# Gate products over 128 columns and the ids' product over 256 in three mixtures of experts

## The chip, the cores and the metric

One Trainium2 chip, one NeuronCore of it. The metric is the device time of one execution in microseconds (us), for seed 0 inputs. The launch puts the whole network into one program.

## The reference, cut to what matters

The network has eight layers on 1354 tokens of width 256: four graph layers and four others. Three of the others are mixtures of experts (16, 8 and 8 experts, two per token). The last of them:

```python
gate_logits = xf @ gate_w.T
weights, indices = jax.lax.top_k(gate_logits, TOP_K)
weights = jax.nn.softmax(weights, axis=-1)
combine = jnp.zeros((N, E), dtype=xf.dtype).at[jnp.arange(N)[:, None], indices].add(weights)
out = jnp.zeros_like(xf)
for e in range(E):
    h = jax.nn.silu(xf @ w1[e].T) * (xf @ w3[e].T)
    y = h @ w2[e].T
    out = out + combine[:, e:e + 1] * y
```

The first has a bias per gate, relu in place of the gated silu, a softmax over all 16 experts and a layer norm at its end; the second has hidden width 1024.

## The kernel before

Tokens lie in 11 tiles of 128 rows (the last has 74). `mixture` is called three times. It sends each token to a row of a slot, a slot being 128 rows that belong to one expert: 37 slots in the first mixture, 29 in the second and third. A mixture has a front, which computes the routing, and then a loop over the slots.

The front, in the order of its engines' own queues:

- TensorE transposes a tile of x (`turn`, L1660, two transposes into a PSUM bank), ScalarE copies it to SBUF (L1764), and TensorE multiplies it by the gates (`score`, L1668, two float32 matmuls into `plog`). The loop runs two tiles ahead with the transposes. The stationary operand of a score is the tile's 128x128 block and the moving one the gate matrix `wg`, E columns wide (16 or 8). A float32 matmul leaves two records in the profile, a transpose one.
- VectorE waits for 6 scored tiles and then for all 11 (`SCORES`, L1879), scales the logits, and finds the two best experts of each token. TensorE counts tokens per expert (L1679 to L1683). VectorE works out each token's slot and row, and builds `token_col` (L1947) and the two halves of `in_row` (L1951), in float32r.
- TensorE has `hold(14)` here: 28 records of identity times identity into a bank that nobody reads. Then `per_slot` (L1690, L1700) makes 22 products with `in_row` as the stationary operand and W = S + 1 columns of `token_col` as the moving one (38 or 30), 11 for each half, summed in `pid`: the ids. VectorE turns `pid` into `ids` (L1964), and GpSimd fetches four slots' rows by them with indirect DMAs (L2098), for which the normalised rows must be stored too (ScalarE L1769 and its DMAs L1772).
- Behind the ids' product TensorE has `hold(18)`, 36 records, then the transposes of the first slot's rows (L1709) and the first expert product (`go_up`, L1723). ScalarE and VectorE copy the expert's weights meanwhile (L1640, L1820, L2037), as soon as the table of experts is ready (L1962), and ScalarE copies the turned rows (L1785).
- The weights in the order of SyncE's queue: expert 0, zeros and x into the accumulator in DRAM, then expert 1.

The gate matrices of all three mixtures are made once, in `start_stage`: raw gates less their column mean (L273). Engines meet at semaphores; the order on each engine is the order of the code.

Of the kernel before, what the change touches and what calls it, by code (L numbers as in the profile page):

```python
# [6 lines left out]
F32R = mybir.dt.float32r  # L7
# [6 lines left out]
P = 128  # L14
N = 1354
NT = -(-N // P)
TAIL = N - (NT - 1) * P
NP = NT * P
D = 256
DC = D // P  # L20
# [6 lines left out]
EXPERTS = (16, 8, 8)  # L27
# [54 lines left out]
class Shared:  # L82


    def __init__(self, sb):
        self.x, self.stats = sb("x", [P, NT, D]), sb("stats", [P, NT, 6])
        self.ident, self.ones, self.zeros = sb("ident", [P, P]), sb("ones", [P, P]), sb("zeros", [P, D])
        self.iota = sb("iota", [P, P])
        self.past_end = sb("past_end", [P, NT])
        self.ones_r, self.before_less = sb("ones_r", [P, P], F32R), sb("before_less", [P, P], F32R)  # L90
        self.carry = sb("carry", [P, max(EXPERTS), NT])
        self.token_base, self.spare_row = sb("token_base", [P, NT]), sb("spare_row", [P, 1])
        self.gates = [sb(f"gates{n}", [P, DC, E]) for n, E in enumerate(EXPERTS)]
        self.gate_bias = sb("gate_bias", [P, EXPERTS[0]])


# [77 lines left out]
class Stage:  # L174
# [16 lines left out]
    def sb(self, name, shape, dt=F32):  # L191
        return self.ctx.enter_context(self.nc.sbuf_tensor(f"{self.name}_{name}", shape, dt))
# [15 lines left out]
def start_stage(nc, g, d, held):  # L208

    with Stage(nc, "start") as st:  # L210
# [2 lines left out]
        before = st.sb("before", [P, P])  # L213
        raw = [st.sb(f"raw{n}", [P, DC, E]) for n, E in enumerate(EXPERTS)]
        sums = st.banks("sums", 1)
        loaded, made, filled, gates_in, summed = (st.sem(x) for x in ("loaded", "made", "filled", "gates_in", "summed"))
        x_in = [st.sem(f"x_in{b}") for b in range(len(GROUPS))]
        block = st.block()

# [40 lines left out]
        @block.vector  # L260
        def _(dve):
            dve.memset(g.zeros[:, :], 0.0).then_inc(made, 1)
            dve.memset(g.ones[:, :], 1.0).then_inc(made, 1)
            dve.memset(g.carry[:, :, :], 1.0).then_inc(made, 1)
            dve.wait_ge(made, 3)
            dve.memset(g.carry[:, :, 0], 0.0).then_inc(made, 1)
            dve.tensor_copy(g.ones_r[:, :], g.ones[:, :]).then_inc(made, 1)
            dve.wait_ge(filled, 8)
            dve.tensor_copy(g.before_less[:, :], before[:, :]).then_inc(made, 1)

            dve.wait_ge(summed, 1)
            for n, E in enumerate(EXPERTS):
                dve.scalar_tensor_tensor(g.gates[n][:, :, :], each(sums[:, n * P:n * P + E], DC), -1.0 / D,  # L273
                                         raw[n][:, :, :], ALU.mult, ALU.add).then_inc(made, 1)
            for b, (k0, k1) in enumerate(GROUPS):
                dve.wait_ge(x_in[b], 16)
                for i in range(k0, k1):
                    dve.bn_stats(g.stats[:, i, :], g.x[:, i, :]).then_inc(made, 1)
            dve.wait_ge(made, 9 + NT)


def inverse_root(dve, rstd, variance, root, asked, ready, step):
# [521 lines left out]
def each(ap, n):  # L804

    return ap.unsqueeze(1).to_broadcast([ap.shape[0], n, ap.shape[1]])
# [665 lines left out]
def mixture(nc, g, d, n, gated, over_all, known=False, result=None):  # L1472


    E, H, S = EXPERTS[n], HIDDEN[n], SLOTS[n]
    U = 2 * H if gated else H
    KH = H // P
    W = S + 1
# [5 lines left out]
    with Stage(nc, f"mix{n}") as st:  # L1484
# [6 lines left out]
        xtb = [st.sb(f"xtb{b}", [P, DC, P]) for b in range(3)]  # L1491
        wg = g.gates[n]
# [14 lines left out]
        slot_i, row_i, col_i = (st.sb(x, [P, 2, NT], I32) for x in ("slot_i", "row_i", "col_i"))  # L1507
        in_col = st.sb("in_col", [P, 2 * NT, W])
        in_row = st.sb("in_row", [P, 2, NT, P], F32R)
        token_col = st.sb("token_col", [P, 2 * NT, W], F32R)  # L1510
        share_col = st.sb("share_col", [P, 2, 2 * NT, W], F32R)
        share, share_low = st.sb("share", [P, 2, NT]), st.sb("share_low", [P, 2, NT])
        share_high = st.sb("share_high", [P, 2, NT], F32R)
# [20 lines left out]
        plog = [st.banks(f"plog{b}", 1) for b in range(2)]  # L1534
# [19 lines left out]
        BACK = [(0, 3), (3, 6), (6, 9), (9, NT)]  # L1554
        reloaded = [st.sem(f"reloaded{b}") for b in range(len(BACK))]
        params_in, offset_added, joined = (st.sem(x) for x in ("params_in", "offset_added", "joined"))
        written = st.sem("written")
        SCORES = [(0, 6), (6, NT)]
        block = st.block()

# [93 lines left out]
        def _(pe):  # L1654
# [8 lines left out]
            def score(a):  # L1663
                part = int(a >= SCORES[1][0])
                at_col = (a - SCORES[part][0]) * E
                pe.wait_ge(xt_ready, a + 1)
                for c in range(DC):
                    ins = pe.matmul(plog[part][:, at_col:at_col + E], xtb[a % 3][:, c, :], wg[:, c, :],  # L1668
                                    start=(c == 0), stop=(c == DC - 1))
                ins.then_inc(scored, 1)  # L1670

# [11 lines left out]
                      start=False, stop=True).then_inc(ranked, 1)  # L1683

            def per_slot(out, moving, count, begun):
                for k in range(2):
                    pe.wait_ge(*begun[k])
                    for i in range(NT):
                        m = rows_of(i)
                        ins = pe.matmul(out, in_row[0:m, k, i, :], moving(m, k * NT + i),  # L1690
                                        start=(k == 0 and i == 0), stop=(k == 1 and i == NT - 1))
                ins.then_inc(count, 1)
# [4 lines left out]
                    pe.matmul(pup[1][0][:, 0:P], g.ident[:, :], g.ident[:, :], start=True, stop=True)  # L1697

            hold(14)
            per_slot(pid[:, 0:W], lambda m, ki: token_col[0:m, ki, :], ids_found, [(spread, 1), (spread, 2)])  # L1700

            hold(18)

# [149 lines left out]
        def _(dve):  # L1853
# [8 lines left out]
            def inverse_root():  # L1862
# [8 lines left out]
                then(dve.tensor_scalar(sq, sq, -0.5, 1.5, ALU.mult, ALU.add))  # L1871
                then(dve.tensor_tensor(rstd[:, :], half_, sq, ALU.mult))

            take_stats(dve, stats, g.x, mv, stats_done, known)
            inverse_root()
            dve.scalar_tensor_tensor(nudge[:, :], mv[:, :, 0], -1.0, rstd[:, :], ALU.mult, ALU.mult).then_inc(rstd_ready, 1)
# [387 lines left out]
```

## Time and profile before

| | us |
|---|---|
| median of 3 runs | 2007.47 |
| lowest and highest | 2005.85, 2011.32 |
| the profiled execution, its own time | 2012.09 |
| its span in the profile | 2010.3 |
| TensorE busy | 1778.3 (88%) |
| VectorE busy | 1413.0 (70%) |
| ScalarE busy | 1095.4 (54%) |
| GpSimd busy | 574.2 (29%) |

The profile is of one execution. PE is TensorE's matmuls, PEld its weight loads, DVE is VectorE, ACT ScalarE, POOL GpSimd. PEclk is the TensorE clock that was granted, as a share of 2.4 GHz; it has two levels, 1.0 and 0.5 (1.2 GHz), and a value between them is a mean over a stretch with both. A matmul's record begins when it begins to stream and ends when its result is out, so records overlap, and their spacing, not their duration, is what one of them costs.

### The profile page before, as it was taken

What the parts mean: (1) busy time and instruction counts of PE and PEld (TensorE: products, weight loads), DVE (VectorE), ACT (ScalarE), POOL (GpSimd) and SP (SyncE); (2) the same over time, 40 slices, a digit from 0 to 9 for tenths busy, and PEclk for the clock granted to TensorE, in tenths of its full rate; (3) what the DMA queues carried; (4) which work ended last, traced back from release to release, by engine and by line L of the source; (5) the groups of instructions that cost most, each with busy time, mean ns of one, the idle gap of its engine ahead of it and who ended that gap; (6) DMA issues with size and microseconds to landing.
All of it is one profiled execution on the core that took longest, in us unless ns stands there. A gap on an engine that the chain in (4) does not pass through costs nothing. (4 is left out here: it accounts for less than half of the span.)

```text
span 2010.3 us, 38830 instructions
## 1 busy us (share of the span) xinstructions
PE 1778.3 (88%) x13118; PEld 1668.0 (83%) x13118; DVE 1413.0 (70%) x2651; ACT 1095.4 (54%) x1821; POOL 574.2 (29%) x363
## 2 busy tenths in 40 slices
PE   7899798999992947999999989999996788599997
PEld 4797698999992925899999979999994578599997
DVE  5564665788886665999999975555554399656664
ACT  2333333888881324677777755666663244357674
POOL 0110310444531000233323103444420065035552
PEclk9899897999996969899999978999997799699999
DMA  1220224577522301000000042435112111424432
GB/s 56 87 90 0 87 72 160 148 233 245 151 31 71 130 31 48 18 16 30 15 29 16 13 179 80 151 107 151 25 17 53 49 64 52 157 80 128 128 80 47
DMA packets 54523, 167.26 MB, mean 83 GB/s; under 512 B 7296, under 2 KB 34304, under 8 KB 46944
## 3 DMA queue, kind: packets, MB, share of 16 engines
q1 hardware_dynamic: 30416, 134.94, 19.1%
q0 software_dynamic: 18240, 24.92, 7.1%
q10 hardware_dynamic: 5776, 6.24, 0.9%
q8 instruction: 52, 0.85, 0.2%
q14 instruction: 39, 0.32, 0.1%
HBM read 144.18 MB, written 23.28 MB: 83 GB/s over the span
## 5 line engine op out<-in xcount | busy, mean ns | idle before, releaser
L1723 PE MATMUL mix_pup<-mix_rows_t,mix_up 128*128 128x128 f32 x4432 | 512.4, 276 | 2.8 <-ACT mix_rows_t L1785 2.8
L1723 PEld LDWEIGHTS mix_pup<-mix_rows_t,mix_up 128*128 128x128 f32 x4432 | 504.7, 192 | 4.2 <-ACT mix_rows_t L1785 4.2
L2037 DVE TENSOR_TENSOR mix_down<-mix_w_down,mix_down 128x2048 fp32r<-128x2048 f32 (+1 forms) x95 | 202.3, 2129 | 161.5 <-ACT mix_down L1820 160.3
L2107 POOL DMA_INDIRECT slot_out<-mix_y,mix_ids x95 | 155.7, 1639 | 403.1 <-ACT mix_y L1794 272.3
L2098 POOL DMA_INDIRECT mix_rows<-slot_rows,mix_ids x95 | 206.3, 2171 | 225.4 <-DVE mix_ids L1964 178.2
L77 PE MATMUL mix_pout<-mix_down,mix_h_t 128*128 128x256 f32 x702 | 206.1, 294 | 2.7 <-ACT mix_y L1794 1.5
L79 PE MATMUL mix_pout<-mix_down,mix_h_t 128*128 128x256 f32 x702 | 198.3, 282 | 0.0
L78 PE MATMUL mix_pout<-mix_down,mix_h_t 128*128 128x256 f32 x702 | 198.2, 282 | 0.0
L1151 ACT CAST heads_att_t<-heads_turned 128x512 fp32r<-128x512 f32 (+1 forms) x352 | 132.4, 461 | 108.3 <-PE heads_turned L1094 108.2
L1640 ACT COPY mix_up<-mix_w_up 128x1800 f32 (+2 forms) x95 | 160.4, 1688 | 29.4 <-issue 28.4
L1820 ACT CAST mix_down<-mix_w_down 128x2048 fp32r (+1 forms) x95 | 167.4, 1763 | 11.6 <-PE mix_pout L79 10.8
L1218 DVE TENSOR_TENSOR heads_att_t<-heads_turned,heads_att_t 128x512 fp32r<-128x512 f32 (+1 forms) x352 | 158.8, 513 | 0.0
L1104 PE MATMUL heads_out<-heads_att_t,heads_v 128*128 128x256 f32 (+1 forms) x968 | 143.7, 297 | 0.0
L1199 DVE CUSTOM_DVE_ANT_0 heads_p<-heads_scores,heads_mask 128x1354 f32<-128x1354 f32 x88 | 137.6, 1564 | 5.3 <-PE heads_scores L1082 4.1
L1082 PE MATMUL heads_scores<-heads_kt,heads_qs 128*128 128x512 f32 x528 | 126.9, 376 | 13.4 <-DMA heads_wo<-in_w_o 9.9
L77 PEld LDWEIGHTS mix_pout<-mix_down,mix_h_t 128*128 128x128 f32 x702 | 134.0, 191 | 3.2 <-issue 3.2
L2018 DVE TENSOR_TENSOR mix_h_t<-mix_h,mix_h_t 128x512 fp32r<-128x512 f32 (+1 forms) x190 | 118.1, 647 | 23.1 <-ACT mix_h_t L1815 17.2
L78 PEld LDWEIGHTS mix_pout<-mix_down,mix_h_t 128*128 128x128 f32 x702 | 134.2, 191 | 0.0
L79 PEld LDWEIGHTS mix_pout<-mix_down,mix_h_t 128*128 128x128 f32 x702 | 133.9, 191 | 0.0
L1157 ACT ACTIVATE heads_p<-heads_p,heads_neg 128x1354 f32<-128x1354 f32 x88 | 127.2, 1445 | 7.3 <-DVE heads_neg L1199 7.3
L1104 PEld LDWEIGHTS heads_out<-heads_att_t,heads_v 128*128 128x128 f32 (+1 forms) x968 | 125.7, 189 | 4.5
L1801 ACT ACTIVATE mix_half<-mix_pup 128x512 f32<-128x512 f32 x116 | 63.2, 545 | 115.6 <-PE mix_pup L1723 114.7
(349 smaller groups left out, 3846.6 us busy)
## 6 DMA issues: line engine op xcount, KB each, us to landing
mix_w_down<-in_w_down SPq DMA_DIRECT2D x24, 1024.0 KB, 5.2
mix_w_up<-in_w_up SPq DMA_DIRECT2D x16, 1028.0 KB
mix_w_up<-in_w_up SPq DMA_DIRECT2D x8, 2048.0 KB, 7.6
att_adj<-in_adj_rows SPq DMA_DIRECT2D x22, 704.0 KB, 4.1
mix_w_up<-in_w_up SPq DMA_DIRECT2D x8, 1536.0 KB, 6.3
spread_adj<-in_adj_t SPq DMA_DIRECT2D x11, 704.0 KB, 4.1
heads_mask<-in_adj_rows SPq DMA_DIRECT2D x11, 704.0 KB, 4.1
gat_adj<-in_adj_t SPq DMA_DIRECT2D x11, 704.0 KB, 4.1
```

The source lines that it names most:

```text
L77: pe.matmul(out, lh, rh, start=start, stop=False)
L78: pe.matmul(out, lh, rl, start=False, stop=False)
L79: return pe.matmul(out, ll, rh, start=False, stop=stop)
L1104: ins = pe.matmul(out[:, 0:2 * P], v[0:m, k, h, :, :].rearrange("p a k -> p (a k)"), att_t[h % 2][0:m, :, k, :], start=(k == 0), stop=(k = ...
L1199: dve.tensor_tensor_reduce(out=p[h % 2][:, :], in0=scores[:, 0:N], in1=mask[u][:, 0:N], scale=-SCALE, scalar=3.0e38, op0=ALU.add, op1=ALU.min,
L1218: ins = dve.tensor_tensor(low, bank, high.bitcast(F32), ALU.subtract)
L1640: copy(up[u][:, a:b].unsqueeze(1), weights.up[:, bass.ds(own_side, 1), a:b]).then_inc(done, 1)
L1723: ins = pe.matmul(pup[b][k][:, (m - m0) * P:(m - m0 + 1) * P], up[u][:, w:w + P], rows_t[u][:, c, :], start=(c == 0), stop=(c == DC - 1))
L1820: act.copy(down[t[2]][0][:, :].unsqueeze(1), weights.down[:, bass.ds(own_side, 1), 0:KH * D]) \
L2037: dve.tensor_tensor(low[:, :].unsqueeze(1), weights.down[:, bass.ds(own_side, 1), 0:KH * D], high[:, :].bitcast(F32).unsqueeze(1), ALU.sub ...
L2098: pool.indirect_dma_start(out=rows[j % 4][:, :], out_offset=None, in_=tok[:, :], in_offset=bass.IndirectOffsetOnAxis(ap=ids[:, j:j + 1], a ...
L2107: pool.indirect_dma_start(out=acc[:, :], out_offset=bass.IndirectOffsetOnAxis(ap=ids[:, j:j + 1], axis=0), in_=y[u][:, :], in_offset=None, ...
```

## The change

Two products of each front stream more columns.

The gates' tiles become 128 columns wide. Three memsets on VectorE in the start stage zero the columns beyond E, and a score writes 128 columns of `plog`, of which the next tile's score overwrites all but the first E.

The ids' product reads 256 columns from tile ki's first column on, and writes 256 columns of `pid`. `token_col` becomes the front part of `token_wide`, which is 256 columns longer, so that the last tile's read stays inside it; a copy of zeros fills that tail, on VectorE at the start of each mixture, and TensorE waits for it before the ids' product. Columns beyond the first W of `pid` aren't read.

```diff
-        self.gates = [sb(f"gates{n}", [P, DC, E]) for n, E in enumerate(EXPERTS)]
+        self.gates = [sb(f"gates{n}", [P, DC, P]) for n in range(len(EXPERTS))]
...
             dve.memset(g.carry[:, :, :], 1.0).then_inc(made, 1)
+            for n, E in enumerate(EXPERTS):
+                dve.memset(g.gates[n][:, :, E:P], 0.0).then_inc(widened, 1)
...
-                dve.scalar_tensor_tensor(g.gates[n][:, :, :], each(sums[:, n * P:n * P + E], DC), -1.0 / D,
+                dve.scalar_tensor_tensor(g.gates[n][:, :, 0:E], each(sums[:, n * P:n * P + E], DC), -1.0 / D,
...
             dve.wait_ge(made, 9 + NT)
+            dve.wait_ge(widened, len(EXPERTS))
...
-        token_col = st.sb("token_col", [P, 2 * NT, W], F32R)
+        token_wide = st.sb("token_wide", [P, 2 * NT * W + D], F32R)
+        token_col = token_wide[:, 0:2 * NT * W].rearrange("p (k w) -> p k w", w=W)
...
-                    ins = pe.matmul(plog[part][:, at_col:at_col + E], xtb[a % 3][:, c, :], wg[:, c, :],
+                    ins = pe.matmul(plog[part][:, at_col:at_col + P], xtb[a % 3][:, c, :], wg[:, c, :],
...
             hold(14)
-            per_slot(pid[:, 0:W], lambda m, ki: token_col[0:m, ki, :], ids_found, [(spread, 1), (spread, 2)])
+            pe.wait_ge(tail_made, 1)
+            per_slot(pid[:, 0:D], lambda m, ki: token_wide[0:m, ki * W:ki * W + D], ids_found, [(spread, 1), (spread, 2)])
...
+            dve.tensor_copy(token_wide[:, 2 * NT * W:], g.zeros[:, :]).then_inc(tail_made, 1)
             take_stats(dve, stats, g.x, mv, stats_done, known)
```

## Rows read from the trace of the kernel before

**Rows 1.** The windows view of long stretches, columns in the first line.
```profile
core 0: us, PE busy (x) PEld busy (x) DVE busy (x) ACT busy (x) POOL busy (x), PEclk, DMA share, GB/s
...
319.00:356.00 37.00, 31.01 (x159) 30.00 (x160) 23.27 (x96) 16.60 (x31) 4.04 (x4) 0.58 0.67 228
356.00:1182.00 826.00, 736.33 (x5448) 688.68 (x5448) 697.48 (x1487) 534.90 (x966) 228.32 (x160) 0.95 0.24 74
1182.00:1216.00 34.00, 29.11 (x156) 28.25 (x154) 22.80 (x103) 16.07 (x30) 5.19 (x4) 0.60 0.78 288
...
1735.00:1769.00 34.00, 29.74 (x157) 28.73 (x156) 22.81 (x103) 15.31 (x30) 5.06 (x4) 0.59 0.69 242
```

**Rows 2.** The windows view, stages of the second mixture's front.
```profile
1183.40:1195.60 12.20, 12.12 (x60) 12.02 (x60) 5.68 (x46) 5.59 (x15) 0.00 (x0) 0.50 0.98 355
...
1198.80:1203.20 4.40, 4.40 (x22) 4.40 (x22) 4.02 (x15) 2.84 (x5) 0.00 (x0) 0.50 0.98 410
...
1205.00:1206.70 1.70, 1.40 (x11) 1.30 (x11) 1.63 (x1) 0.00 (x0) 0.00 (x0) 1.00 1.08 383
1206.70:1209.20 2.50, 2.40 (x12) 2.40 (x12) 1.18 (x5) 0.00 (x0) 0.00 (x0) 0.50 0.33 113
```

**Rows 3.** The windows view, stages of the first and the third mixture's front.
```profile
337.40:343.00 5.60, 5.60 (x28) 5.60 (x28) 5.22 (x16) 2.01 (x4) 0.00 (x0) 0.50 0.93 311
...
348.50:353.30 4.80, 4.80 (x23) 4.80 (x24) 2.62 (x8) 3.06 (x2) 3.10 (x4) 0.50 0.57 217
...
1736.60:1748.70 12.10, 12.10 (x60) 12.02 (x60) 5.63 (x45) 5.51 (x15) 0.00 (x0) 0.50 1.03 357
...
1758.10:1759.70 1.60, 1.40 (x11) 1.30 (x11) 1.50 (x1) 0.00 (x0) 0.00 (x0) 0.98 0.05 16
```

**Rows 4.** Timeline, VectorE's second logits: start, time, instruction, [idle before].
```profile
1195.60 0.20 DVE L1884 TENSOR_TENSOR mix_logits<-mix_plog,mix_rstd 128x40 f32<-128x40 f32 x1 [3.47 <-PE mix_plog L1668]
```

**Rows 5.** The timeline, second mixture, from the ids' product to two first products.
```profile
1206.80 2.53 PE L1690 MATMUL mix_plog<-mix_token_col,mix_in_row 128*128 128x30 f32 x11 [0.37 <-DVEq L1954]
...
1209.17 6.33 PE L1697 MATMUL mix_pup<-ident 128*128 128x128 f32 x36
1209.37 0.25 DVE L1964 TENSOR_SCALAR mix_ids<-mix_plog,spare_row 128x29 uint32<-128x29 f32 x1 [1.25 <-PE mix_plog L1690]
...
1215.76 0.37 ACT L1785 COPY mix_rows_t<-mix_prow 128x256 f32<-128x256 f32 x1 [2.35 <-PE mix_prow L1709]
...
1216.18 7.41 PE L1723 MATMUL mix_pup<-mix_rows_t,mix_up 128*128 128x128 f32 x64 [0.46 <-ACT mix_rows_t L1785]
...
1226.70 9.04 PE L1723 MATMUL mix_pup<-mix_rows_t,mix_up 128*128 128x128 f32 x64 [0.46 <-ACT mix_rows_t L1785]
```

**Rows 6.** Windows view: tile att_out; tile heads_turned; all instructions, two stretches.
```profile
314.00:316.90 2.90, 2.90 (x28) 2.90 (x27) 0.00 (x0) 1.00 0.00 0
...
810.80:814.20 3.40, 2.48 (x11) 2.03 (x10) 1.59 (x3) 1.71 (x4) 0.51 0.00 0
...
810.80:814.20 3.40, 3.40 (x16) 3.18 (x15) 3.08 (x5) 2.06 (x5) 0.00 (x0) 0.51 0.00 0
814.20:817.60 3.40, 3.05 (x24) 2.66 (x24) 2.75 (x6) 2.65 (x7) 0.00 (x0) 1.00 0.00 0
```

**Rows 7.** Timeline: ids of the first mixture, first row copies of first and third.
```profile
348.73 0.26 DVE L1964 TENSOR_SCALAR mix_ids<-mix_plog,spare_row 128x37 uint32<-128x37 f32 x1 [0.32 <-PE mix_plog L1690]
...
355.35 0.37 ACT L1785 COPY mix_rows_t<-mix_prow 128x256 f32<-128x256 f32 x1 [1.62 <-PE mix_prow L1709]
...
1768.81 0.37 ACT L1785 COPY mix_rows_t<-mix_prow 128x256 f32<-128x256 f32 x1 [3.13 <-PE mix_prow L1709]
```

**Rows 8.** The source view of the fetches' line: DMA times.
```profile
DMA to landing us min/median/max: 2.7/4.3/7.6
```

**Rows 9.** The timeline of VectorE in the start stage.
```profile
0.83 0.27 DVE L262 MEMSET zeros<- 128x256 f32 x1 [0.71 <-PEq L2254]
...
6.37 0.35 DVE L273 SCALAR_TENSOR_TENSOR gates<-start_sums,start_raw 128x32 f32<-128x32 f32 x3 [3.85 <-PE start_sums L236]
```

More of the change, by code:

```diff
@@ L215, in start_stage @@
         sums = st.banks("sums", 1)
-        loaded, made, filled, gates_in, summed = (st.sem(x) for x in ("loaded", "made", "filled", "gates_in", "summed"))
+        loaded, made, filled, gates_in, summed, widened = (
+            st.sem(x) for x in ("loaded", "made", "filled", "gates_in", "summed", "widened"))
         x_in = [st.sem(f"x_in{b}") for b in range(len(GROUPS))]
@@ L1556, in mixture @@
         params_in, offset_added, joined = (st.sem(x) for x in ("params_in", "offset_added", "joined"))
-        written = st.sem("written")
+        written, tail_made = st.sem("written"), st.sem("tail_made")
         SCORES = [(0, 6), (6, NT)]
```

## The prediction

> **What bounds the kernel now.** I read first the busy and clock rows of long stretches. In the two long expert loops and the layers between them TensorE is busy 0.89 of the time and its granted clock is 0.95; in the three fronts of the mixtures (routing, before the first expert product) TensorE counts as busy for 31, 29 and 30 us of 37, 34 and 34 us, but at a clock of 0.58 to 0.60 [rows 1]. So 105 us of the kernel run near half clock, and the change touches nothing but these.
>
> Next the stages of one front. The gate stretch shows TensorE busy 12.12 us of 12.20 in 60 records at clock 0.50 (1.2 GHz of 2.4), so it is never short of work, yet the clock doesn't rise [rows 2]; the third mixture shows the same 60 records in 12.10 us at 0.50, one row of two alike, the first's being the other [rows 3]. VectorE waits 3.47 us for the last score, so the stretch lies on the path [rows 4]. The ids' product shows 11 matmuls in 1.40 us at clock 1.00, then the other 11 in 2.53 us: the clock has fallen to 0.50 [rows 2, 5]. VectorE waits 1.25 us for it before it can write the ids; then TensorE runs 36 held records (18 dummy products) in 6.33 us, and ScalarE waits 2.35 us for TensorE before it can copy the first turned rows [rows 5]. In contrast the held products, 128 columns wide and without gaps, begin at 0.50 each time and the clock has risen after 4.4 us, 5.6 us and 4.8 us [rows 2, 3]. The difference between what raises the clock and what doesn't is, in these rows, the width that is streamed: 8, 16, 30 or 38 columns against 128.
>
> **Gate products, 128 columns.** A record (a float32 matmul makes two) takes the weight load's time now. At clock 0.50 a held record of 128 columns takes 5.60 us / 28 = 0.20 to 0.21 us in the hold row, and the gate stretch's 60 records, 44 of gates and 16 transposes, take 12.1 / 60 = 0.20 [rows 2, 3]. So widening is nearly free at the low clock: 60 x 0.213 = 12.8 us, 0.7 us more per mixture. At the full clock 64 records of the same shape take 7.41 us, 0.115 each with the drain of the last, some 0.112 without it [rows 5]. If the clock rises 4.6 us into the stretch (between the 4.4, 5.6 and 4.8 of the holds), 21.6 records are done by then and 38.4 x 0.112 = 4.3 us remain: 8.9 us in place of 12.1, a gain of 3.2 us per mixture. The bounds are a rise after 3.0 us (8.1 us, gain 4.0) and after 6.4 us (9.8, gain 2.3); beyond that a clock that never falls at the stage's start (6.7, gain 5.4), and one that never rises (loss 0.7). VectorE's work behind the last score, and the first hold beside it, aren't touched; I let the gain through whole. ScalarE's copy of a turned tile, 0.37 us like the one of the rows [rows 5], fits in the 0.67 us that a tile's six records take at full clock.
>
> 16 of the 60 records are transposes, so it matters whether they count as activity. The row of the heads stage has 2.48 us of transposes in a 3.40 us stretch at 0.51, with products around them and no gap, and 1.00 behind it [rows 6]: transposes did not keep the clock down there. The Trainium skill (TensorE: Matmul & The Clock Gate, Part 4: PE-mode transpose) says the reverse, that in transpose mode the full clock doesn't engage; by it the stretch might stay at 0.50 and its gain of 3.2 become the loss of 0.7. The trace disagrees, so the rule is a rival and no more.
>
> That the extra gate columns are zeros speaks little against it: the held products stream an identity matrix, nearly all zeros, and raise the clock.
>
> **Ids' product, 256 columns.** At full clock the attention's 256-column products run 28 records in 2.90 us, about 0.11 each [rows 6], as the 30-column ones do now (11 in 1.40 with start and drain). So no cost at 1.00, and at 0.50 256 columns are 0.213 us, the present spacing. Stretches of the new product with its 0.4 us gap are mostly full, and I take the clock as staying at 1.00. The second half then takes 1.3 us in place of 2.53: gain 1.2 us. VectorE's other work (expert tables) covers all but 1.25 us of the wait, which is just enough in the second and third mixtures; in the first the wait is only 0.32 us [rows 7], so 0.3 us is gained.
>
> **The second hold** gains because it now starts at full clock: 36 x 0.112 + 0.15 = 4.2 us in place of 6.33, 2.1 us. Nothing of its code changes.
>
> **What is late next.** ScalarE's copies of the expert's weights hang on the tables, not on the ids, so they come 3.2 us earlier only. ScalarE's present idle time before the first row copy is 1.62, 2.35 and 3.13 us in the three mixtures [rows 5, 7], so the first expert product can gain at most 3.2 + 1.62 = 4.8, 3.2 + 2.35 = 5.5 and 3.2 + 3.13 = 6.3 us. TensorE's own sum is 3.2 + 0.3 + 2.1 = 5.6, 6.5 and 6.5: ScalarE decides in the first and third, 4.8 and 6.3. In the second it is DMA. Its 16 engines are at 1.08 during the first half of the ids' product, and at a mean of 0.33 from 1206.7 to 1209.2 [rows 2]: the stores of the normalised rows, for which GpSimd waits too, end there. Ids that are ready at 1205.0 find them under way. With the fetch starting at 1208.3 and 2.7 us to landing, the shortest of its row [rows 8], then 0.4 us of transposes and 0.42 us of copy [rows 5], the first product starts near 1212.0 in place of 1216.18: 4.1 us. The bounds are 3.3 (traffic ends at 1209.2) and 5.5 (it doesn't bind). In the third mixture the traffic is gone by then, 0.05 at 1758.1 [rows 3].
>
> From there on the loops are TensorE's, so what is gained stays: 4.8 + 4.1 + 6.3 = 15.2 us. But in the first two mixtures TensorE now stands some 2.2 to 2.7 us between the shorter hold and the first product, and that may let the clock fall. One such fall is in the trace: the same 64 records take 9.04 us in place of 7.41 [rows 5], 1.6 us. I count one of the two: 15.2 - 1.6 = 13.6 us.
>
> **Small edits at nothing.** Three memsets of 112 or 120 columns x 2 in the start stage cost less than 0.27 us each, the row of a 256-column one; VectorE is idle 3.85 us behind them [rows 9]. The tail copy of 256 columns, the same 0.27 us, comes before VectorE's statistics in each mixture and is covered by the 3.47 us that it waits for scores [rows 4], which becomes about half; bare it would cost 0.8 us in all. TensorE's added wait for tail_made names a copy that stands ahead of the whole scoring on VectorE; behind it is queued only the ids' product, which waits longer for in_row. VectorE's wait for the memsets is the last of its stage.
>
> **The rivals.**
> 1. *The gates don't raise the clock* (transposes between them), the ids' product does keep it. The first product then gains the smaller of ScalarE's idle time and of the ids' and the hold's 2.4, 3.3 and 3.3: 1.62 + 2.35 + 3.13 = 7.1 us, less 3 x 0.7: 5.0 us, 2002.5. Against it: [rows 6].
> 2. *Given back.* Longer idle time before the ids' product and before the first product lets the clock fall at both in most mixtures: four more falls at 1.6 us each, 13.6 - 6.4 = 7 us, 2000.3. For it: the hold was counted for a clock that rises late; against: the gap before the ids' product grows only if the first hold runs fast.
> 3. *Width does nothing for the clock*: 3 x 0.7 + 0.1 x 3 = 2.4 us slower, 2009.9. Against it: the holds.
> 4. *Slower.* The clock doesn't answer, and the ids' product pays two passes per column, as a float32 one does. By columns that is 0.427 us a record at 0.50, where its 22 now take 1.40 + 2.53 = 3.9 us: 9.4 - 3.9 = 5.5 more per mixture, with the gates' 0.7 in all 18.6 us, 2026. It decides from a record time over 0.21 us. Against it: the attention's products have the same type and width at 0.11.
>
> **How the numbers follow.** The profiled execution took 2012.1 us (span 2010.3); the sum gives 1998.5 against it. The runs' median is 2007.47, 4.6 us lower, and I forecast against that: 2007.5 - 13.6 = 1993.9, say 1994. Chances: forecast 0.72, rival 1 0.09, rival 2 0.09, rival 3 0.05, rival 4 0.05. The forecast's own range is 1989 (rises after 3.0 us, no fall, no DMA bound: 5.6 + 5.5 + 7.1 = 18.2 us) to 1998 (rises after 6.4 us, two falls: 3.9 + 3.3 + 5.4 - 3.2 = 9.4); it begins at 1988 for a front that stays at full clock throughout, and to hold the time 8 times in 10 it reaches over rivals 1 and 2 to 2003. A measurement of this kernel tells about 0.3% (6 us) from no change. Faster by more than that, below 2001.4: 0.72, and most of rival 2, 0.08, together 0.80. Within it: rivals 1 and 3 and the rest, 0.15. Slower: rival 4, 0.05.
>
> **What would show it.** Right: the gate stretches 8 to 10 us, their clock at 0.5 and then 1.0; the second half of the ids' product in about 1.3 us; the second hold 4.2 us; TensorE idle before the first row transposes, released by DMA or GpSimd in the second mixture. Wrong: gate stretches of 12.8 us at 0.50; ids' records over 0.12 us at clock 1.00; cold products of 0.213 us at the start of an expert loop more than once; the end of the second mixture's row stores moving the fetch hardly at all.

## The result, and the profile after

| | before | after |
|---|---|---|
| median of 12 runs each, taken side by side, us | 2010.51 | 2003.88 |
| lowest and highest | 2005.85, 2013.78 | 2000.13, 2008.73 |
| the profiled execution, its own time | 2012.09 | 2001.39 |
| its span, mean granted clock | 2010.3, 0.931 | 1999.6, 0.947 |

The ratio of the two is 0.9969, with a 95% interval of 0.996 to 0.9979: the change gains 6.2 us (4.2 to 8.0). The forecast was 13.6 us, from 2007.47 us, the median of three runs; over twelve runs the kernel before stands at 2010.51. The two profiled executions alone lie 10.7 us apart, which is more than the change does: the one of before is 1.6 us above its kernel's median, the one of after 2.5 us below.

Long stretches of after, in the windows view (columns as in [rows 1], which this answers):

```profile
318.00:351.00 33.00, 25.16 (x160) 23.80 (x161) 22.32 (x96) 16.64 (x32) 4.07 (x5) 0.79 0.75 252
351.00:1178.00 827.00, 737.09 (x5445) 689.27 (x5443) 697.71 (x1486) 534.51 (x965) 230.78 (x160) 0.95 0.25 74
1178.00:1210.00 32.00, 23.65 (x158) 22.46 (x158) 24.31 (x104) 16.56 (x30) 3.28 (x3) 0.84 0.83 303
1728.00:1757.00 29.00, 22.32 (x159) 21.16 (x160) 22.48 (x103) 15.62 (x30) 4.01 (x3) 0.87 0.79 281
```

The three fronts run at clocks of 0.79 to 0.87 in place of 0.58 to 0.60, and are 32 to 33 and 29 us long; the loops and layers between them are as they were. The stages of the second front, to set beside [rows 2]: gate stretch, end of the first hold, the two halves of the ids' product, second hold, start of the first expert product.

```profile
1179.90:1189.70 9.80, 9.74 (x60) 9.55 (x60) 5.87 (x47) 4.56 (x14) 0.00 (x0) 0.70 0.96 351
...
1199.10:1200.80 1.70, 1.56 (x11) 1.37 (x11) 1.60 (x1) 0.00 (x0) 0.00 (x0) 1.00 0.99 404
1200.80:1202.40 1.60, 1.59 (x13) 1.59 (x14) 1.19 (x5) 0.00 (x0) 0.00 (x0) 1.00 1.06 376
1202.40:1206.40 4.00, 4.00 (x36) 3.81 (x35) 2.31 (x7) 2.67 (x2) 0.29 (x1) 1.00 0.44 152
...
1209.90:1213.30 3.40, 3.40 (x17) 3.40 (x18) 2.04 (x2) 2.49 (x2) 3.10 (x2) 0.53 0.18 59
```

The 60 gate records take 9.8 us where they took 12.2, the ids' second half 1.6 us where it took 2.5, the hold 4.18 (its record starts at 1202.22) where it took 6.33. The first product starts cold. The same stages of the first front (gate stretch in two parts) and the third (gate stretch in two parts, first hold, the idle time behind it, the ids' two halves), for [rows 3]:

```profile
320.10:325.60 5.50, 5.50 (x26) 5.50 (x27) 1.09 (x6) 1.71 (x6) 0.00 (x0) 0.50 0.95 368
325.60:329.70 4.10, 4.07 (x36) 3.88 (x35) 2.20 (x23) 2.82 (x8) 0.00 (x0) 0.99 0.52 149
...
1729.90:1731.90 2.00, 2.00 (x9) 2.00 (x10) 2.00 (x8) 0.81 (x3) 0.00 (x0) 0.50 0.96 375
1731.90:1737.80 5.90, 5.87 (x53) 5.67 (x51) 3.81 (x40) 3.59 (x12) 0.00 (x0) 1.00 0.98 331
1740.70:1744.20 3.50, 3.40 (x30) 3.21 (x29) 3.12 (x15) 2.63 (x6) 0.00 (x0) 1.00 1.05 428
1744.20:1747.20 3.00, 0.00 (x0) 0.01 (x1) 2.82 (x4) 1.09 (x2) 0.00 (x0) 1.00 0.98 395
1747.20:1748.90 1.70, 1.54 (x12) 1.34 (x12) 1.58 (x1) 0.00 (x0) 0.00 (x0) 1.00 1.07 380
1748.90:1751.60 2.70, 2.70 (x13) 2.70 (x14) 1.20 (x6) 0.00 (x0) 0.00 (x0) 0.52 0.59 206
```

Two things stand out in the third front. The clock rises only 2.0 us into the gate stretch, so the first hold is warm from its start and ends 3.0 us before the ids' product; and that product's second half is again cold, 2.7 us. The timeline of the second front, for [rows 4, 5]:

```profile
1189.69 0.20 DVE L1892 TENSOR_TENSOR mix_logits<-mix_plog,mix_rstd 128x40 f32<-128x40 f32 x1 [1.13 <-PE mix_plog L1673]
...
1199.13 3.25 PE L1696 MATMUL mix_plog<-mix_token_wide,mix_in_row 128*128 128x256 f32 x22 [1.50 <-DVEq L1962]
...
1202.42 0.25 DVE L1972 TENSOR_SCALAR mix_ids<-mix_plog,spare_row 128x29 uint32<-128x29 f32 x1 [0.29 <-PE mix_plog L1696]
...
1206.11 1.08 POOL L2106 DMA_INDIRECT mix_rows<-slot_rows,mix_ids  x1 [75.29 <-DMA slot_rows<-mix_xn]
...
1208.98 0.44 PE L1716 MATMUL mix_prow<-ident,mix_rows 128*128 128x128 f32 x2 [2.58 <-DMA mix_rows<-slot_rows,mix_ids]
...
1209.88 8.94 PE L1730 MATMUL mix_pup<-mix_rows_t,mix_up 128*128 128x128 f32 x64 [0.46 <-ACT mix_rows_t L1792]
```

The ids are written at 1202.42, but GpSimd issues the fetch only at 1206.11, released by the row stores, and TensorE waits 2.58 us for it to land; the first 64 products then take 8.94 us, the cold form of [rows 5].

### The profile page after: what moved, and what is told of

Its sections match the earlier page's. It is cut to its first block and busy times, and to the rows that moved or that the text cites. A ratio compares the mean times of both kernels' runs of the same rounds, so it can differ in the third digit from the quotient of the medians.

```text
span 1999.6 us, 38840 instructions
## 1 busy us (share of the span) xinstructions
PE 1758.9 (88%) x13118; PEld 1648.2 (82%) x13118; DVE 1413.9 (71%) x2657; ACT 1094.9 (55%) x1821; POOL 575.0 (29%) x363
## 5 line engine op out<-in xcount | busy, mean ns | idle before, releaser
L2115 POOL DMA_INDIRECT slot_out<-mix_y,mix_ids x95 | 165.7, 1744 | 399.7 <-ACT mix_y L1801 272.6
L2106 POOL DMA_INDIRECT mix_rows<-slot_rows,mix_ids x95 | 197.9, 2083 | 216.0 <-DVE mix_ids L1972 95.9
L1827 ACT CAST mix_down<-mix_w_down 128x2048 fp32r (+1 forms) x95 | 167.5, 1763 | 11.7 <-PE mix_pout L79 10.7
```

The source lines that it names most:

```text
L1827: act.copy(down[t[2]][0][:, :].unsqueeze(1), weights.down[:, bass.ds(own_side, 1), 0:KH * D]) \
L2106: pool.indirect_dma_start(out=rows[j % 4][:, :], out_offset=None, in_=tok[:, :], in_offset=bass.IndirectOffsetOnAxis(ap=ids[:, j:j + 1], a ...
L2115: pool.indirect_dma_start(out=acc[:, :], out_offset=bass.IndirectOffsetOnAxis(ap=ids[:, j:j + 1], axis=0), in_=y[u][:, :], in_offset=None, ...
```

## The experiments

Each ran beside the kernel before on the same chip. Two measures stand in the table: the median with its ratio, and from the profile's timeline the time from a front's first transpose to its first expert product, for the three fronts (after, second front: 1209.88 - 1178.15 = 31.73 us), with their sum. Two changed kernels are compared through their ratios to before.

| kernel | median (runs) | ratio to before | first, second, third | sum |
|---|---|---|---|---|
| before | 2010.51 (12) | | 36.59, 34.51, 34.41 | 105.5 |
| before_again | 2008.21 (1) | | 36.59, 32.75, 34.47 | 103.8 |
| after | 2003.88 (12) | 0.9969 (0.996 to 0.9979) | 32.32, 31.73, 28.63 | 92.7 |
| after_again | 2001.12 (1) | | 32.25, 31.80, 28.73 | 92.8 |
| after_timed | 2003.65 (6) | 0.9959 (0.9943 to 0.9975) | 32.22, 32.65, 28.62 | 93.5 |
| gates_only | 2003.02 (6) | 0.9967 (0.9955 to 0.998) | 33.81, 32.01, 31.52 | 97.3 |
| ids_only | 2006.44 (12) | 0.9983 (0.9975 to 0.9992) | 34.87, 32.53, 31.41 | 98.8 |
| gates_64 | 2008.64 (1) | | 34.96, 32.16, 31.50 | 98.6 |
| wide_shares | 2000.93 (6) | 0.9955 (0.9943 to 0.9967) | 32.24, 31.82, 28.25 | 92.3 |
| stores_first | 2009.02 (12) | 0.9992 (0.9981 to 1.0002) | 30.37, 33.15, 32.30 | 95.8 |
| acc_late | 2002.42 (6) | 0.9954 (0.9941 to 0.9968) | 32.24, 31.52, 27.90 | 91.7 |
| bridge | 2000.28 (6) | 0.9943 (0.9929 to 0.9957) | 32.22, 32.66, 30.73 | 95.6 |
| rehold | 2002.48 (6) | 0.9955 (0.9941 to 0.9969) | 30.68, 31.72, 28.96 | 91.4 |
| fetch_first | 1999.08 (5) | 0.9944 (0.993 to 0.9957) | 31.18, 29.81, 28.23 | 89.2 |

My theory was that both edits act through the clock, and that what they gain is partly lost behind them, at a DMA bound in the second front and at new falls of the clock. The rivals were that one edit does all of it, and that the front gains as forecast while the loops give it back.

**Each edit alone.** gates_only narrows the ids' product again:

```diff
-per_slot(pid[:, 0:D], lambda m, ki: token_wide[0:m, ki * W:ki * W + D], ids_found, ...)
+per_slot(pid[:, 0:W], lambda m, ki: token_col[0:m, ki, :], ids_found, ...)
```

> Only the gate products are widened to 128 columns; the ids' product streams 30 or 38 as before. Theory (the two gains add, both at the first expert product): gate stretches of about 11.3 us or less in place of 13.9 measured from the first transpose to the last score's end, the ids' second half still about 2.4 us at clock 0.5, the second hold above 6 us; first expert product 2.5 to 3 us earlier per front, 8 us in all, of which about half reaches the end: ratio 0.998. Rival (the gates' gain is lost before the ids, since the row stores or ScalarE hold the rest): the first product less than 1 us earlier per front, ratio 0.9995 or above.

ids_only narrows the gate products:

```diff
-ins = pe.matmul(plog[part][:, at_col:at_col + P], xtb[a % 3][:, c, :], wg[:, c, :],
+ins = pe.matmul(plog[part][:, at_col:at_col + E], xtb[a % 3][:, c, :], wg[:, c, 0:E],
```

> Only the ids' product is widened to 256 columns; the gate products stream 8 or 16 as before (the gate tiles stay 128 wide in SBUF). Theory: gate stretches of 13.9 us at clock 0.5 as before, the second half of the ids' product about 1.5 us at 1.0, the second hold about 4 us; first product earlier by about 1.6, 2.4 and 3.1 us (ScalarE's former idle time), 7 us in all, ratio 0.997 to 0.9985. Rival (the idle time of TensorE that is left before the first product lets the clock fall and gives it back): cold products at the start of the loops, ratio 0.9995.

Against the mean of the two profiles of before (104.7), the fronts' sum falls by 7.3 us with the gates alone, by 5.9 with the ids alone, and by 11.7 with both (mean of three profiles, 93.0), so both shorten the fronts, and they overlap by 1.5 us. (Each alone was expected at about 8 and 7 us.) In the whole kernel's time it is less clear: the ratio of the gates alone, 0.9967, is that of both (0.9969 and 0.9959), so that the ids' edit adds anything to the gates' at the end isn't shown. The clock behind the fronts differs too: ids_only has no fall of it at its first expert products, gates_only has two, before one and after two. With the narrow ids' product the third front is cold there too, and so is the start of the hold behind it (the timeline of gates_only, then of ids_only's second front):

```profile
1743.27 3.37 PE L1703 MATMUL mix_pup<-ident 128*128 128x128 f32 x28
1749.77 4.84 PE L1696 MATMUL mix_plog<-mix_token_wide,mix_in_row 128*128 128x30 f32 x22 [3.13 <-DVEq L1962]
1754.45 6.42 PE L1703 MATMUL mix_pup<-ident 128*128 128x128 f32 x36
```

```profile
1208.31 4.18 PE L1703 MATMUL mix_pup<-ident 128*128 128x128 f32 x36
1213.41 0.44 PE L1716 MATMUL mix_prow<-ident,mix_rows 128*128 128x128 f32 x2 [0.92 <-DMA mix_rows<-slot_rows,mix_ids]
```

In the second front the hold takes 4.18 us with the ids' edit alone, where it took 6.33 before [rows 5]. In ids_only TensorE waits 0.92 us for the fetch where in after it waits 2.58: the earlier the ids, the more of their gain the row stores take.

**Is it the width, and how much of it?** gates_64 streams 64 gate columns:

```diff
-ins = pe.matmul(plog[part][:, at_col:at_col + P], xtb[a % 3][:, c, :], wg[:, c, :],
+ins = pe.matmul(plog[part][:, at_col:at_col + 64], xtb[a % 3][:, c, :], wg[:, c, 0:64],
```

> The changed kernel with gate products of 64 columns in place of 128 (the columns beyond 64 aren't streamed; ids' product of 256 as in the changed kernel). A record's time at the low clock stays the weight load's 0.213 us. Theory (the clock answers to the columns that are streamed, and half the width with full-width transposes between isn't enough): gate stretches of 13.9 us at clock 0.50, as with 8 columns, first products as in the run with only the ids' product widened (34.9, 32.5 and 31.4 us). Rival (what counts is that extra columns are streamed at all, or the wider tiles in SBUF): gate stretches under 12 us with a rise inside.

The windows view, gate stretches of its second and first front:

```profile
1185.80:1198.00 12.20, 12.18 (x60) 12.02 (x60) 5.87 (x46) 5.57 (x15) 0.00 (x0) 0.50 0.98 358
322.90:335.10 12.20, 12.19 (x60) 12.00 (x60) 3.29 (x29) 5.53 (x15) 0.00 (x0) 0.50 0.64 215
```

This is what was expected of it. With 64 columns the stretch is that of before, at 0.50 throughout, and the sum of the fronts, 98.6 us, is that of ids_only (98.8). The same 16 transposes lie in it as at 128 columns, so the gain comes from the gate products' width.

**The fall behind the shares' product.** wide_shares streams 128 columns of each share half (256 a record) in place of the slots' own 60 or 76 a record:

```diff
-share_col = st.sb("share_col", [P, 2, 2 * NT, W], F32R)
+share_wide = st.sb("share_wide", [P, 2, 2 * NT * W + P], F32R)
...
-per_slot(pshare[:, 0:2 * W], lambda m, ki: share_col[0:m, :, ki, :], shares_found,
+per_slot(pshare[:, 0:2 * P], lambda m, ki: share_wide[0:m, :, ki * W:ki * W + P], shares_found,
```

> The changed kernel, and the shares' product behind the first expert product widened too, from 60 or 76 to 256 columns (128 per part). Theory (part of the front's gain is given back by clock falls around the first expert product, of which the narrow shares' product causes some): no fall of the clock within 3.5 us behind the shares' product, 1 to 2 us less than the changed kernel, ratio to before 0.9962. Rival (falls come from idle time before the first product alone): same time as the changed kernel, ratio 0.9969, falls behind the hold as often.

The profile of before has one fall of the clock behind its first products, after has two (in the second mixture at the first product, in the third behind the shares' product), wide_shares one. Its median is 2000.93 us; the intervals of its ratio and of after's overlap, so a gain over after is likely and not shown. Its third front shows the fall at another place:

```profile
1741.09 5.00 PE L1704 MATMUL mix_pup<-ident 128*128 128x128 f32 x28
1747.58 3.25 PE L1697 MATMUL mix_plog<-mix_token_wide,mix_in_row 128*128 128x256 f32 x22 [1.50 <-DVEq L1964]
1750.67 4.18 PE L1704 MATMUL mix_pup<-ident 128*128 128x128 f32 x36
```

A cold hold (5.00 us) ends 1.50 us before the ids' product, which is then warm; the warm one of after ends 3.1 us before it, and it is half cold. The front's time is nearly the same, 28.25 and 28.63 us. It looks as if the longer idle time made the difference, but the same place in the third profile of after, in acc_late and in fetch_first (both below) says otherwise, in this order:

```profile
1750.45 4.40 PE L1696 MATMUL mix_plog<-mix_token_wide,mix_in_row 128*128 128x256 f32 x22 [1.50 <-DVEq L1962]
...
1746.46 3.27 PE L1698 MATMUL mix_plog<-mix_token_wide,mix_in_row 128*128 128x256 f32 x22 [3.13 <-DVEq L1965]
...
1745.21 3.25 PE L1699 MATMUL mix_plog<-mix_token_wide,mix_in_row 128*128 128x256 f32 x22 [3.12 <-DVEq L1966]
```

after_timed is half cold (4.40 us) behind 1.50 us of idle time, acc_late and fetch_first are warm behind 3.13 and 3.12. So the length of the idle time ahead of the product doesn't tell whether the clock falls in it, and the cause of the fall stays open.

**How steady is it?** The same two kernels again: after_again and before_again in one run each, after_timed in six.

> The changed kernel once more, for a second profile. Theory: the three fronts again reach their first product 3 to 6 us earlier than before (the first profile showed 4.3, 2.8 and 5.8), and what differs from profile to profile is where in the layers behind them the clock falls. Rival: the fronts themselves differ by over 3 us from profile to profile, and the first profile was a lucky one.

> The changed kernel again, timed beside before, and a third profile. Theory (the fronts' gain is the same in each run; what differs between runs is how often the clock falls in the layers behind): median 2001 to 2004, ratio 0.9960 to 0.9972, fronts to the first product 92.7 us in all within 0.5, and the spans of its runs go with their granted clocks, 0.005 of clock for about 7 us. Rival (something else than the clock differs): spans that differ by 5 us at the same clock.

> The kernel before once more, for a second profile. Theory: its fronts take 36.6, 34.5 and 34.4 us to the first product again, within 0.5 us, with the gate stretches at clock 0.50 throughout; the total differs with the falls in other layers only. Rival: its fronts vary by more than 1 us, so that a single profile of it says little of the change.

The fronts of after repeat within 0.1 us but for the second (31.73 to 32.65). before_again missed its expectation of 0.5 us: before's second front has 34.51 and 32.75. In the shorter one the second half of the narrow ids' product is warm without any edit, 1.40 us where [rows 5] have 2.53:

```profile
1204.26 1.40 PE L1690 MATMUL mix_plog<-mix_token_col,mix_in_row 128*128 128x30 f32 x11 [0.37 <-DVEq L1954]
```

Each of the three profiles of after has two falls behind first products, each of the two of before one. after_timed's ratio, 0.9959, agrees with the first, 0.9969. So 6 to 8 us is the gain, and 10.7 is what one lucky pair shows.

**What holds the second front.** stores_first lets SyncE wait for the row stores before it loads expert 1's weights; it and the next four are built on wide_shares.

```diff
+                sp.wait_ge(rows_ready, NT)
```

> The changed kernel with the shares' product widened, and SyncE in the second and third mixtures waits for all normalised rows before it issues the loads of expert 1's weights, so that ScalarE's stores of these rows don't share the DMA engines with them. Theory (in the second mixture the first fetch waits for these stores: TensorE idle 2.6 us before the first row transposes, released by a DMA): that wait falls to under 0.5 us, the first product 30.0 us after the front's start or less in place of 31.8, no clock fall there, in all 2 to 3 us less than with wide shares alone, ratio 0.994. Rival (the fetch itself is slow, not late): the wait stays above 2 us. Expert 1's weights come some 7 us later; if that binds, TensorE waits for ScalarE's copy before the second slot and the gain is lost.

acc_late moves the store of the accumulator's start (g.x) behind all stores of normalised rows:

```diff
-            if n:
-                sp.dma_start(acc_tiles[:, 0:NT, :], g.x[:, :, :]).then_inc(acc_stored, 16)
...
             weights.load_down(sp, 1, 1)
+            if n:
+                sp.wait_ge(tok_stored, 64)
+                sp.dma_start(acc_tiles[:, 0:NT, :], g.x[:, :, :]).then_inc(acc_stored, 16)
```

> Wide shares, and in the second and third mixtures the store of x into the accumulator (1.4 MB) is issued behind the loads of expert 1 and the landing of the normalised rows, where it was ahead of them. Theory (the second mixture's first fetch waits for DMA traffic ahead of the row stores; there it was issued 3.7 us after the ids): the row stores land some 3 us earlier, the fetch follows the ids by 0.5 us, TensorE's wait before the row transposes falls from 2.7 us to under 0.5, the first product about 29.3 us after the front's start in place of 31.8, 2.5 us less than with wide shares alone, ratio 0.9943. Rival (that traffic isn't what delays it): wait above 2 us, ratio 0.9955. The first adds into the accumulator come some 10 us later than its store; if that binds, GpSimd is late with fetches and the second slot starts late.

stores_first, timeline of the second front:

```profile
1201.13 4.18 PE L1705 MATMUL mix_pup<-ident 128*128 128x128 f32 x36
...
1210.13 0.69 PE L1718 MATMUL mix_prow<-ident,mix_rows 128*128 128x128 f32 x2 [4.81 <-DMA mix_rows<-slot_rows,mix_ids]
```

Both expectations were missed. In stores_first the wait for the fetch grows from 2.72 us in wide_shares to 4.81, in the third front from 0.74 to 3.28, the clock falls at both first products, and the ratio goes back from 0.9955 to 0.9992. acc_late, timeline and windows view:

```profile
1199.28 0.25 DVE L1975 TENSOR_SCALAR mix_ids<-mix_plog,spare_row 128x29 uint32<-128x29 f32 x1 [0.29 <-PE mix_plog L1698]
...
1200.21 0.38 SPq L1611 DMA_DIRECT2D slot_out<-x  x1
...
1201.03 1.38 POOL L2109 DMA_INDIRECT mix_rows<-slot_rows,mix_ids  x1 [72.27 <-DMA slot_rows<-mix_xn]
...
1206.43 0.69 PE L1718 MATMUL mix_prow<-ident,mix_rows 128*128 128x128 f32 x2 [3.18 <-DMA mix_rows<-slot_rows,mix_ids]
```

```profile
1203.00:1206.40 3.40, 0.26 (x3) 0.06 (x1) 2.93 (x5) 1.28 (x1) 2.69 (x3) 0.92 1.02 310
```

Now the fetch is issued 1.75 us after the ids' write begins, in after 3.7; but it takes 5.4 us to land, beside the accumulator's store (DMA share 1.02), in after 2.9. The first product gains 0.2 to 0.3 us. The traffic is the same, and in both orders the fetch paid for it; what is left to try is the store behind the fetch, which is fetch_first.

**Covering the idle time.** bridge lengthens the second hold up to the first rows, with 24, 28 and 22 dummy products for the 18:

```diff
-            hold(18)
+            hold((24, 28, 22)[n])
```

> Wide shares, and the second hold is 24, 28 and 22 products in the three mixtures in place of 18, so that TensorE isn't idle before the first row transposes. Theory (idle time there lets the clock fall at the start of the second mixture's loop, 1.6 us): no cold record within 8 us of the first product, the first products at most 0.6 us later; 1 us less than with wide shares, ratio 0.995. Rival (the fall comes from elsewhere, or the longer hold delays the transposes): ratio 0.9955 to 0.996, first products later by 0.5 us each.

rehold puts 6 more dummy products ahead of the ids' product, behind a wait for token_col:

```diff
             hold(14)
+            pe.wait_ge(col_made, 1)
+            hold(6)
```

> Wide shares, and after its first hold TensorE waits for VectorE's token_col and then makes 6 held products more (12 records, 1.3 us at full clock) ahead of the ids' product. Theory (where the first hold runs at full clock it ends 3 us before the ids' product, and the clock falls in the product: 2.6 us in place of 1.6 for its second half, and a cold second hold): no cold record in the ids' product of any mixture, ids 23 us or less after the third front's start; against wide shares alone 0 to 2 us less, ratio 0.9945 to 0.9955. Rival (the holds don't matter, the phase does): the clock falls in the ids' product of one mixture all the same; or the 12 records run cold (2.6 us) and delay the ids by 1 us, ratio 0.996.

bridge's third front, and behind it rehold's first loop, both timelines of TensorE:

```profile
1741.81 3.37 PE L1704 MATMUL mix_pup<-ident 128*128 128x128 f32 x28
1748.30 5.04 PE L1697 MATMUL mix_plog<-mix_token_wide,mix_in_row 128*128 128x256 f32 x22 [3.12 <-DVEq L1964]
1753.13 5.52 PE L1704 MATMUL mix_pup<-ident 128*128 128x128 f32 x44
1758.49 0.38 PE L1717 MATMUL mix_prow<-ident,mix_rows 128*128 128x128 f32 x2
```

```profile
351.86 5.46 PE L1733 MATMUL mix_pup<-mix_rows_t,mix_up 128*128 128x128 f32 x32 [1.31 <-ACT mix_rows_t L1795]
357.08 2.89 PE L1697 MATMUL mix_plog<-mix_share_wide,mix_in_row 128*128 128x256 f32 x22
```

In bridge the ids' product is cold as in after (5.04 us), and the longer hold there ends in the row transposes (1758.49), so the front gives up 2.5 us against wide_shares; one fall is left, at the first product of the second mixture, where none was expected. Its ratio and wide_shares' (0.9943 and 0.9955) aren't told apart. In rehold no ids' product is cold, as expected (the third front's ids are at 24.1 us, where 23 or less was expected), but the clock falls at two first products (5.46 us for 32 records is one of them; the same 32 take 3.84 in after); the fronts' shortest sum but one, 91.4, gives a ratio of 0.9955, that of wide_shares. Here a fall that was kept out of one place came at another.

**Both together.** fetch_first lets the accumulator's store wait for the first two fetches, with holds of 24, 22 and 22:

```diff
+            if n:
+                sp.wait_ge(rows_in[0], 16)
+                sp.wait_ge(rows_in[1], 16)
+                sp.dma_start(acc_tiles[:, 0:NT, :], g.x[:, :, :]).then_inc(acc_stored, 16)
...
-            hold(18)
+            hold((24, 22, 22)[n])
```

> Wide shares, the store of x into the accumulator in the second and third mixtures issued only when the first two fetches have landed (with acc_late it was in flight beside the first fetch, which then took 5.4 us to land in place of 2.8), and second holds of 24, 22 and 22 products. Theory (the second mixture's first product waits for DMA traffic, first that ahead of the row stores, then that beside the fetch; without both it follows ids and hold): the fetch lands under 3.2 us after its issue, first product at most 29 us after the second front's start in place of 31.8, and no fall of the clock right behind it; first fronts as with wide shares; ratio 0.992 to 0.9945. Rival (the fetch is slow by itself, or what is gained there goes to clock falls elsewhere, as in the changed kernel): first product above 30.5 us, or the front as forecast and still a ratio of 0.9955.

```profile
1204.05 0.25 DVE L1976 TENSOR_SCALAR mix_ids<-mix_plog,spare_row 128x29 uint32<-128x29 f32 x1 [0.29 <-PE mix_plog L1699]
1204.58 1.08 POOL L2110 DMA_INDIRECT mix_rows<-slot_rows,mix_ids  x1 [72.13 <-DVE mix_ids L1976]
...
1208.76 0.38 PE L1719 MATMUL mix_prow<-ident,mix_rows 128*128 128x128 f32 x2
...
1209.70 0.38 SPq L1612 DMA_DIRECT2D slot_out<-x  x1
```

The fetch is now released by the ids, 0.5 us after their write begins, and has landed when the hold ends, so that TensorE waits for nothing; the second front is 29.81 us, 2.0 us shorter than wide_shares' (at most 29 was expected), and no clock falls at a first product. The ratio is 0.9944, some 11 us below before. Its interval and those of bridge and wide_shares overlap.

## Why the prediction was wrong

The direction held, and so did the clock as what is gained; the size did not. The gain was forecast at 13.6 us and came out at 6.2 (8.2 in the second measurement). The median, 2003.88, lies 10.0 us above the forecast and 0.9 us above the range's end. Of the 10.0 us, 3.0 are the kernel before, 2010.51 against the 2007.47 that the forecast started from, and this is the scatter of the runs; the other 7.0 are the gain. By the prediction's own steps, in means over the three profiles of after and the two of before:

1. *Gates, 3.2 us a front, 9.6 in all: right.* The last score comes 2.6, 2.7 and 4.2 us earlier, 9.5 in all. In the first profile of after the clock rose 5.5, 5.9 (0.6 of 9.8 us at 0.50 make the mean of 0.70) and 2.0 us into the stretch, where the prediction took 4.6. The price of width at the low clock is the forecast one, 26 records in 5.5 us. Transposes between the products did not keep the clock down: the rise comes within the 60 records of which 16 are transposes. The Trainium skill (TensorE: Matmul & The Clock Gate, Part 4: PE-mode transpose) says that the full clock doesn't engage in transpose mode; the trace disagrees for this mixed stretch (0.50, then 0.99 and 1.00), and rival 1 falls with it.
2. *The ids' product stays at 1.00: wrong in the third front.* It holds in the first two, where after's 22 records take 3.27 and 3.25 us. In the third they take 4.32, 4.26 and 4.40 us in the three profiles; the second half took 2.7 us at 0.52, as before. What the step left out is that a gate stretch that ends warm lets the hold begin warm, 3.4 us in place of 5.4, and end 3.1 us before the product in two of the three. The prediction names this as a condition of rival 2 and gave it no term. Whether it is the cause stays open: after_timed fell behind 1.50 us, acc_late and fetch_first did not behind 3.1. The ids come 2.7, 3.2 and 4.2 us earlier, 10.1 where the step had 12.3.
3. *First products, 4.8, 4.1 and 6.3 us: wrong in the second.* Measured 4.3, 1.6 and 5.8 (2.8 in the second against the profile of before that the prediction used, whose twin was 1.8 us quicker there). The bound was named, DMA, and mis-sized: the fetch was to be issued 26.6 us after the front's first transpose (1208.3) and land in 2.7; it was issued at 28.0 and landed in 2.9. The end of the row stores did not move with the scores: in nine profiles (before_again, the three of after, gates_only, ids_only, wide_shares, bridge, rehold) GpSimd waits for them and issues the fetch 27.9 to 28.2 us after the front's first transpose, with the ids written anywhere from 22.4 (after_timed) to 26.7 us (ids_only). In acc_late and fetch_first, where the accumulator's store isn't ahead of them, the fetch is issued at 25.0 and 24.8 us. This is the largest miss, 2.5 us of the 3.5 by which 15.2 falls to 11.7, and 1.3 of them stand against the prediction's own profile too.
4. *One more fall in the loops, 1.6 us: right in number, not in place.* There is one more. The stretches from a mixture's first expert product to its third took 54.3, 54.2 and 55.1 us in all in the profiles of after and 52.8 twice in those of before, so 1.8 us are given back. The added fall sits in the third mixture, behind the shares' product, where the prediction expected it in one of the first two; in the second the fall of before has moved ahead, to the first product.
5. *The rest of the kernel unchanged: 2.1 us off.* What lies outside the fronts and these stretches took 1852.6, 1852.3 and 1854.3 us in the profiles of after, 1852.0 and 1849.8 in those of before. In all three of after, and in neither of before, the clock falls in a projection behind the first mixture, after the same idle time (windows view, after and then before):

```profile
755.60:759.00 3.40, 1.58 (x7) 0.90 (x6) 2.37 (x7) 0.58 (x1) 0.00 (x0) 1.00 0.00 0
759.00:762.50 3.50, 3.50 (x10) 2.75 (x9) 1.22 (x5) 0.58 (x1) 0.00 (x0) 0.52 0.02 5
```

```profile
759.60:763.00 3.40, 1.57 (x5) 0.69 (x5) 2.37 (x6) 0.59 (x1) 0.00 (x0) 1.00 0.00 0
763.00:766.50 3.50, 3.50 (x18) 3.06 (x18) 2.16 (x6) 0.74 (x2) 0.00 (x0) 1.00 0.02 5
```

The sum is then 11.7 - 1.8 - 2.1 = 7.8 us, which is the difference of the mean spans (2008.35 and 2000.57). The two ratios' 6.2 and 8.2 us lie on both sides of it.

Rival 2 forecast a gain of 7 us, which is near what was measured, but by four more falls at 1.6 us, in the ids' products and at the first products of most mixtures. There is one more behind the fronts and one cold half of an ids' product that the forecast had warm, and the largest term is the tighter DMA bound, which rival 2 shares with the forecast as mis-sized; its number would have been luck.

What stays open: what makes the clock fall in the third front's ids' product, and whether the projection's fall belongs to the change. The latter is also in gates_64, wide_shares and rehold, and it isn't in gates_only, ids_only, stores_first, acc_late, bridge or fetch_first, behind the same 1.82 us of idle time; so neither edit alone decides it. The same rest of these other kernels is anything from 1850.4 to 1857.1 us, so 2 us of it may be where the clock's falls happen to lie once everything is shifted by a few us. Open too is whether wide_shares and bridge beat after by more than the runs' scatter.

The error of method was in the range: its lower gains came from two more falls and late rises, while the ids' product had one value, the warm one, in every front. The DMA's end had bounds, 3.3 to 5.5 us, but they were taken from the traffic of one stretch of before, and what was measured, 1.6 or 2.8 us, lies below both.

## What to carry to other kernels

A stretch that is bound by weight loads can be widened for the clock's sake at little cost, and the first thing to recompute is every dummy product behind it, since these were counted for the low clock and now end early (3.4 us in place of 5.4 in the third front). When several transfers must all be through before a wait ends, work that is ready earlier gains nothing; move what isn't needed (here the accumulator's store) behind what is, the fetch included. Compare medians of many runs, or several profiles: with falls of the clock that come and go, one pair of profiles gave 10.7 us for a change that is worth 6 to 8.

## What the runs showed of the hardware

- A gate stretch 64 columns wide stayed at clock 0.50 over all 60 records (12.2 us, as with 8 columns), one 128 wide rose to 1.00 after 5.5, 5.9 and 2.0 us. At 0.50 a record cost the same 0.20 to 0.21 us with 8, 64 and 128 columns.
- The length of an idle time did not tell whether the clock would fall behind it. In the third front's ids' product it fell 1.7 us into the work behind 3.0 us of idle TensorE (1744.20 to 1748.90 in after), and in gates_only and bridge behind 3.13 and 3.12 us, but not in acc_late and fetch_first behind 3.13 and 3.12; it did not fall behind 1.50 us in wide_shares, and did behind 1.50 us in after_timed. 1.82 us of idle time stood ahead of both the fallen projection of after and the one of before that stayed at 1.00.
- One fall at the first products cost 1.5 to 1.6 us (8.94 us for 64 records, or 9.04 in [rows 5], against 7.41), and 2.3 in after_timed (9.70), where the clock was low from before the product's start.
- The same indirect fetch took 2.9 us to land at a DMA share of 0.15 (after, 1206.1 to 1209.0) and 5.4 us beside the accumulator's store, at 1.02.
